# The routed loop of a mixture-of-experts kernel: TensorE's loop over four pairs of slots a turn in place of two

## The chip, the cores and the metric

The kernel runs on one core of a Trainium2 chip. The metric is the device time of one execution in microseconds. The kernel before took 334.71 us, the median of three runs (333.63 to 336.2).

## The reference

One transformer layer on x of shape (4, 1024, 128), in float32: a causal attention with one head, then a feed-forward with two shared experts and two routed ones out of eight for every token.

```python
x = x + attention(layernorm(x), Wk, Wq, Wv)            # causal, one head of 128
x = x + ffn(layernorm(x))
# ffn(xf), xf of shape (4096, 128), hidden size 256:
_ffn(x, w1, w2, w3) = silu(x @ w1.T) * (x @ w3.T) @ w2.T
shared = _ffn(xf, shared expert 0) + _ffn(xf, shared expert 1)
logits = xf @ router_w.T + expert_bias
rw, sel = top_k(logits, 2);  rw = softmax(rw)
out = shared + sum over the two chosen experts e of rw_e * _ffn(xf, expert e)
```

## The kernel before, in words

**Stages.** The attention of the four sequences comes first, with the routing of each 512 tokens worked in between. POOL scatters every token's normalised row twice, once for each chosen expert, into a DRAM buffer `xbuf` that is sorted by expert. Then half of the shared experts' work is done (`up` and `down`, groups 0 to 3), then the routed experts, then the other half of the shared experts; the routed results, scattered by POOL into `ybuf`, are read back and added at the end.

**Slots and pairs.** The routed work is cut into 72 slots of 128 rows. A slot belongs to one expert, which is known only at run time. Two slots are a pair: 36 pairs, numbered p. A step i covers two pairs; there are 18 steps. The experts of the slots that a step needs are packed, three bits each, into one word of a table, `step_wi[i]`; TensorE reads that word into a register (`step_word`, L1116), and `expert` (L1070) shifts and masks it to get the offset of the weights.

**The pipeline of a pair.** SP loads the two slots' rows (`load_slots`, L292: two DMAs into `xg`). TensorE transposes them (`x_transpose`, L1074), ACT copies the upper part of the float32 split (`x_out`), DVE takes the rest (`x_rest`), TensorE multiplies by both up matrices in three products (`e_up`, L1083, through `product`, L892 to L896), ACT applies silu, DVE multiplies (`e_mul`), TensorE transposes the result (`h_transpose`, L1095), ACT copies it (`h_out`), TensorE multiplies by the down matrix (`e_down`, L1103), DVE scales by the routing weight (`y_out`, L815, and for the next pairs `row_meta`, L793), POOL scatters to `ybuf` (`send_y`, L380). All tiles are doubled by the parity of the pair.

**What sets the order.** Each engine runs its own program with its own loop over the steps, and each order is written out by hand. TensorE's loop (L1134) works in one turn on four pairs at different stages: the transposes of one, the up product of the one before, the hidden transposes of the one before that and the down product of the one before that, and then the same a pair further on. Engines wait for each other through semaphores that only count up, so in a loop the target is computed from the loop's register: `done(p)` is p + 4, with p = 2i + off. A wait on TensorE that stands ahead of register work is closed by `alone` (L226), an empty increment of a semaphore (L227 in the trace), so that the sequencer takes the wait before it computes the expert's offset.

```python
def done(n):
    return n + 1 + CREDIT                                  # CREDIT = 3
def alone(eng):
    eng.sem_inc(S["passed"], 1)
def load_slots(i, off):                                    # SP, L292
    p, par = 2 * i + off, off % 2
    sp.wait_ge(S["tx"], done(p - 2))
    sp.wait_ge(S["emeta"], done(p - 2))
    for k in range(2):
        r = sp.value_load(slot_ri[0:1, bass.ds(2 * p + k, 1)], ...)
```

TensorE's loop covers i = 1 to 16; steps 0 and 17 stand outside it. The loops of SP, ACT, POOL (i = 0 to 16) and DVE (i = 1 to 16) also work through one step a turn.

Of the kernel before, what the change touches and what calls it, by code (L numbers as in the profile page):

```python
# [20 lines left out]
def done(n):  # L21

    return n + 1 + CREDIT
# [20 lines left out]
def build(nc, x, small, wall, out, xbuf, ybuf, HID, E):  # L44
# [11 lines left out]
    PAIRS = SLOTS // 2  # L56
# [14 lines left out]
    with ExitStack() as ctx:  # L71
# [97 lines left out]
        def bank(n, cols=512, first=0):  # L169
            return ps[:, n * 512 + first:n * 512 + first + cols]  # L170
# [55 lines left out]
        def alone(eng):  # L226
            eng.sem_inc(S["passed"], 1)  # L227
# [661 lines left out]
        def _(pe):  # L889
            credit(pe, "tx", "eh", "eth", "ey")  # L890

            def product(dst, a_hi, a_lo, b_hi, b_lo):  # L892

                pe.matmul(dst, a_lo, b_hi, start=True, stop=False)  # L894
                pe.matmul(dst, a_hi, b_lo, start=False, stop=False)  # L895
                return pe.matmul(dst, a_hi, b_hi, start=False, stop=True)  # L896
# [173 lines left out]
            def expert(word, off, k):  # L1070

                return bass.ds(pe.snap((word >> (3 * (2 + 2 * off + k))) & 7), 1)

            def x_transpose(i, off):  # L1074
                p, par = 2 * i + off, off % 2
                for k in range(2):
                    pe.wait_ge(s_xg[2 * par + k], (i + off // 2 + 1) * 16)
                pe.wait_ge(S["xlo"], done(p - 1))
                for k in range(2):
                    last = pe.transpose(bank(0, P, k * P), xg[:, 2 * par + k, 0:C], ident[:])  # L1080
                last.then_inc(S["tx"], 1)

            def e_up(i, off, word):  # L1083
                p, par = 2 * i + off, off % 2
                pe.wait_ge(S["xlo"], done(p))
                pe.wait_ge(S["emul"], done(p - 2))
                alone(pe)
                for k in range(2):
                    ex, c = expert(word, off, k), slice(k * P, (k + 1) * P)
                    w = [w_parts[:, NSH:NX, :, s, :][:, ex, :, :].rearrange("p o m c -> p (o m) c") for s in range(2)]  # L1090
                    dst = bank(2 + 2 * par + k).rearrange("p (m c) -> p m c", c=P)
                    last = product(dst, gT_hi[par][:, c], gT_lo[par][:, c], w[0], w[1])
                last.then_inc(S["eh"], 1)

            def h_transpose(i, off):  # L1095
                p, par = 2 * i + off, off % 2
                pe.wait_ge(S["emul"], done(p))
                pe.wait_ge(S["ehT"], done(p - 1))
                for j in range(4):
                    last = pe.transpose(bank(1, P, j * P), ehid[par][:, j * P:(j + 1) * P], ident[:])  # L1100
                last.then_inc(S["eth"], 1)

            def e_down(i, off, word):  # L1103
                p, par = 2 * i + off, off % 2
                pe.wait_ge(S["ehT"], done(p))
                pe.wait_ge(S["eyout"], done(p - 2))
                alone(pe)
                for k in range(2):
                    e = expert(word, off, k)
                    for j in range(2):  # L1110
                        w = w_dn[:, NSH:NX, j * C:(j + 1) * C]
                        last = pe.matmul(bank(6 + par, C, k * C), ehT[par][:, (2 * k + j) * P:(2 * k + j + 1) * P],  # L1112
                                         w[:, e, :].rearrange("p o c -> p (o c)"), start=j == 0, stop=j == 1)
                last.then_inc(S["ey"], 1)

            def step_word(i):  # L1116
                return pe.value_load(step_wi[0:1, bass.ds(i, 1)])
# [5 lines left out]
            word = step_word(0)  # L1123
# [7 lines left out]
            e_up(0, 2, word)  # L1131
            h_transpose(0, 1)
            e_down(0, 0, word)
            with pe.Fori(1, PAIRS // 2 - 1) as i:  # L1134
                word = step_word(i)
                x_transpose(i, 2)
                e_up(i, 1, word)
                h_transpose(i, 0)
                e_down(i, -1, word)
                x_transpose(i, 3)  # L1140
                e_up(i, 2, word)
                h_transpose(i, 1)
                e_down(i, 0, word)
            L = PAIRS // 2 - 1
            word = step_word(L)
            e_up(L, 1, word)
# [49 lines left out]
```

## Time and profile before

| what | value |
|---|---|
| median of three runs | 334.71 us |
| the profiled execution's own time | 334.63 us |
| its span, first to last instruction | 332.8 us |
| mean granted TensorE clock | 0.994 |
| TensorE matmul / weight load busy | 93% / 77% |
| DVE / ACT / POOL busy | 62% / 48% / 46% |

The time of an execution is its span and about 1.8 us around it. Busy shares are means over the whole span. In the rows, PE is TensorE's matmul, PEld its weight load, SP the engine that issues most DMAs. A "q" behind an engine's name (PEldq, DVEq, SPq) marks records of the engine's sequencer: register arithmetic, branches, semaphore waits and DMA issues. They aren't counted as busy. TensorE's sequencer records are listed under PEldq. TensorE's loop ran from about 184.7 us to 286.3 us of the span.

### The profile page before, as it was taken

What the parts mean: (1) busy time and instruction counts of PE and PEld (TensorE: products, weight loads), DVE (VectorE), ACT (ScalarE), POOL (GpSimd) and SP (SyncE); (2) the same over time, 40 slices, a digit from 0 to 9 for tenths busy, and PEclk for the clock granted to TensorE, in tenths of its full rate; (3) what the DMA queues carried; (4) which work ended last, traced back from release to release, by engine and by line L of the source; (5) the groups of instructions that cost most, each with busy time, mean ns of one, the idle gap of its engine ahead of it and who ended that gap; (6) DMA issues with size and microseconds to landing.
All of it is one profiled execution on the core that took longest, in us unless ns stands there. A gap on an engine that the chain in (4) does not pass through costs nothing.

```text
span 332.8 us, 7888 instructions
## 1 busy us (share of the span) xinstructions
PE 309.8 (93%) x2018; PEld 257.4 (77%) x2019; DVE 206.2 (62%) x745; ACT 158.3 (48%) x321; POOL 152.8 (46%) x179
## 2 busy tenths in 40 slices
PE   1989889999999998799999999999999999999995
PEld 1667767786777777688887888888888888888885
DVE  5457769658484756557945555655655555545875
ACT  1695677476645546423323544454444544443320
POOL 6100307385747557374700365566656655670000
PEclk9999999999999999989999999999999999999999
DMA  7912232001101011111321232232223223106962
GB/s 208 314 43 63 64 95 70 31 32 35 48 27 48 25 49 34 33 33 34 106 58 32 64 83 79 84 84 79 79 76 91 79 79 84 39 19 203 296 199 63
DMA packets 36773, 27.14 MB, mean 82 GB/s; under 512 B 4354, under 2 KB 33412, under 8 KB 36752
## 3 DMA queue, kind: packets, MB, share of 16 engines
q1 hardware_dynamic: 32400, 18.40, 20.5%
q0 software_dynamic: 4352, 8.47, 7.6%
q8 instruction: 12, 0.20, 0.3%
q14 instruction: 9, 0.07, 0.1%
HBM read 15.23 MB, written 12.14 MB: 82 GB/s over the span
## 4 chain that ended last, share of the span: by engine, by line
PE 83%; DVE 9%; ACT 3%; issue 2%; POOL 1%; DMA 1%; DVEq 0%
PE ps L894 11%; PE ps L1112 10%; PE ps L896 10%; PE ps L895 10%; PE ps L1037 9%; PE ps L958 8%; PE ps L931 5%; PE ps L1100 5%; PE ps L945 4%; PE ps L1080 3%; PE ps L977 2%; PE ps L913 2%; ACT prob L430 2%; DVE nmax L589 2%; PE ps L917 1%
## 5 line engine op out<-in xcount | busy, mean ns | idle before, releaser
L386 POOL DMA_INDIRECT ybuf<-yrow,yid x72 | 70.8, 983 | 61.6 <-DVE yrow L823 43.4
L365 POOL DMA_INDIRECT xbuf<-xrow,pos x64 | 63.1, 985 | 23.3 <-issue 18.0
L812 DVE TENSOR_TENSOR ehid<-esil,ps 128x512 f32<-128x512 f32 x36 | 24.8, 688 | 36.6 <-ACT esil L535 36.6
L535 ACT ACTIVATE esil<-ps 128x512 f32<-128x512 f32 x36 | 21.5, 597 | 43.8 <-PE ps L896 42.4
L502 ACT ACTIVATE sil<-ps 128x512 f32<-128x512 f32 x32 | 19.1, 599 | 47.9 <-PE ps L896 47.8
L958 PE MATMUL ps<-v_sb,pT 128*128 128x129 f32 x288 | 38.6, 279 | 0.0
L1112 PE MATMUL ps<-w_dn,ehT 128*128 x288 | 38.0, 275 | 0.0
L430 ACT ACTIVATE prob<-ps,nmax 128x128 f32<-128x128 f32 (+7 forms) x32 | 23.7, 742 | 29.1 <-DVE nmax L589 28.9
L372 POOL TENSOR_TENSOR rstd<-veps,mhalf 128x4 f32<-128x4 f32 (+1 forms) x8 | 11.2, 1394 | 55.7 <-DVE veps L616 55.7
L931 PE MATMUL ps<-xT,yT 128*128 128x512 f32 (+3 forms) x96 | 36.2, 487 | 0.0
L958 PEld LDWEIGHTS ps<-v_sb,pT 128*128 128x128 f32 x288 | 34.8, 192 | 0.5 <-ACT pT L439 0.2
L1112 PEld LDWEIGHTS ps<-w_dn,ehT 128*128 128x128 f32 x288 | 35.1, 192 | 0.1
L894 PE MATMUL ps<-w_parts,gT_lo 128*128 x72 | 31.7, 440 | 2.7 <-issue 1.1
L894 PE MATMUL ps<-x2h,w_parts 128*128 128x512 f32 x64 | 28.3, 442 | 2.2 <-issue 2.2
L896 PE MATMUL ps<-w_parts,gT_hi 128*128 x72 | 28.5, 396 | 0.0
L895 PE MATMUL ps<-w_parts,gT_hi 128*128 x72 | 28.3, 393 | 0.0
L589 DVE TENSOR_REDUCE nmax<-ps 128x1 f32<-128x128 f32 (+7 forms) x32 | 23.8, 748 | 4.5 <-PE ps L932 4.5
L598 DVE RECIPROCAL rinv<-ps 128x1 f32<-128x1 f32 x32 | 5.6, 177 | 32.4 <-PE ps L958 32.3
L895 PE MATMUL ps<-x2l,w_parts 128*128 128x512 f32 x64 | 25.7, 401 | 0.0
L896 PE MATMUL ps<-x2h,w_parts 128*128 128x512 f32 x64 | 25.6, 401 | 0.0
L945 PE MATMUL ps<-ident,prob 128*128 128x128 f32 x144 | 21.5, 276 | 3.3 <-ACT prob L430 2.4
L945 PEld LDWEIGHTS ps<-ident,prob 128*128 128x128 f32 x144 | 16.2, 141 | 10.7 <-ACT prob L430 5.2
(135 smaller groups left out, 604.5 us busy)
## 6 DMA issues: line engine op xcount, KB each, us to landing
xg<-xbuf SPq DMA_DIRECT2D x72, 65.0 KB, 1.9
raw<-wall SPq DMA_DIRECT2D x10, 256.0 KB, 2.7
xrow<-ybuf SPq DMA_DIRECT2D x8, 256.0 KB, 5.3
out<-x_all SPq DMA_DIRECT2D x8, 256.0 KB, 2.8
x_all<-x SPq DMA_DIRECT2D x3, 512.0 KB, 7.6
w_dn<-wall SPq DMA_DIRECT2D x1, 1280.0 KB, 8.8
ybuf<-yrow,yid POOLq DMA_INDIRECT x72, 2.3
xbuf<-padrow SPq DMA_DIRECT2D x16, 65.0 KB, 1.8
```

What stands on the lines that cost most here:

```text
L365: pl.indirect_dma_start(out=xbuf, out_offset=bass.IndirectOffsetOnAxis(ap=pos[:, g, n:n + 1], axis=0), in_=xrow[k][b % 2][:, tile, :], in_ ...
L386: pl.indirect_dma_start(out=ybuf, out_offset=bass.IndirectOffsetOnAxis(ap=yid[par][:, k:k + 1], axis=0), in_=yrow[par][:, k, :], in_offset ...
L430: act.activation(prob[k % 2][:, 0:(i + 1) * P], bank(2 * (k % 2), (i + 1) * P), ACT.Exp, bias=nmax[:, n:n + 1]).then_inc(S["prob"], 1)
L589: ve.tensor_reduce(nmax[:, n:n + 1], bank(2 * (k % 2), (i + 1) * P), AXX, ALU.max, negate=True).then_inc(S["nmax"], 1)
L894: pe.matmul(dst, a_lo, b_hi, start=True, stop=False)
L895: pe.matmul(dst, a_hi, b_lo, start=False, stop=False)
L896: return pe.matmul(dst, a_hi, b_hi, start=False, stop=True)
L931: pe.matmul(bank(base, c1 - c0, c0), yT[b % 2][:, q], xT[b % 2][:, c0:c1], start=True, stop=c1 < width)
L945: last = pe.transpose(bank(chunk_bank(c), P, (j - j0) * P), prob[k % 2][:, j * P:(j + 1) * P], ident[:])
L958: last = pe.matmul(bank(6, C + 1), pT[n % 2][:, j * P:(j + 1) * P], v_sb[b % 2][:, j, 0:C + 1], start=j == 0, stop=j == i)
L1037: last = pe.matmul(bank(down_bank(g), C, t * C), hs[g % 2][u][:, t * P:(t + 1) * P], w_dn[:, u // 2, c:c + C], start=u == 0 and t == 0, st ...
L1112: last = pe.matmul(bank(6 + par, C, k * C), ehT[par][:, (2 * k + j) * P:(2 * k + j + 1) * P], w[:, e, :].rearrange("p o c -> p (o c)"), st ...
```

## The change

TensorE's loop has 8 turns in place of 16, and its body holds the old body twice, written for i = 2j + 1 and i = 2j + 2. Nothing else is changed; the other engines' loops stay as they are.

```diff
-            with pe.Fori(1, PAIRS // 2 - 1) as i:
-                word = step_word(i)
-                x_transpose(i, 2)
-                e_up(i, 1, word)
-                h_transpose(i, 0)
-                e_down(i, -1, word)
-                x_transpose(i, 3)
-                e_up(i, 2, word)
-                h_transpose(i, 1)
-                e_down(i, 0, word)
+            with pe.Fori(0, PAIRS // 4 - 1) as j:
+                for i in (2 * j + 1, 2 * j + 2):
+                    word = step_word(i)
+                    x_transpose(i, 2)
+                    e_up(i, 1, word)
+                    h_transpose(i, 0)
+                    e_down(i, -1, word)
+                    x_transpose(i, 3)
+                    e_up(i, 2, word)
+                    h_transpose(i, 1)
+                    e_down(i, 0, word)
```

PAIRS is 36, so the loops are `Fori(1, 17)` and `Fori(0, 8)`.

## Rows read from the trace of the kernel before

**Rows 1.** The page: the span, and busy time of TensorE.

```profile
span 332.8 us, 7888 instructions
PE 309.8 (93%) x2018; PEld 257.4 (77%) x2019; DVE 206.2 (62%) x745; ACT 158.3 (48%) x321; POOL 152.8 (46%) x179
```

**Rows 2.** Waits, 192.6 to 285 us: us in total, times, longest.

```profile
ACT esil L535 <- PE ps L896: 34.2, 28, 1.5
...
POOL ybuf L386 <- DVE yrow L823: 21.6, 23, 1.2
...
PEld ps L894 <- issue: 6.0, 15, 0.4
```

**Rows 3.** Timeline of weight loads, 217.9 to 224.8: start, us, idle before.

```profile
218.16 0.19 PEld L894 LDWEIGHTS ps<-w_parts,gT_lo 128*128 128x128 f32 x1 [0.38 <-issue]
...
221.10 0.19 PEld L894 LDWEIGHTS ps<-w_parts,gT_lo 128*128 128x128 f32 x1
...
223.93 0.20 PEld L1080 LDWEIGHTS ps<-ident,xg 128*128 128x128 f32 x2
224.56 0.19 PEld L894 LDWEIGHTS ps<-w_parts,gT_lo 128*128 128x128 f32 x1 [0.43 <-issue]
```

**Rows 4.** Lines' records, turn 216.54:222.88 (then 222.7:223.4): ns min/median/max, first and last start.

```profile
L1134 PEldq COMPARE_BRANCH  x1: 220/220/220, 216.5 to 216.5; - x1
L1134 PEldq FUSED_REGOPS  x1: 50/50/50, 216.8 to 216.8; - x1
L1134 PEldq ALU_OP  x1: 36/36/36, 222.8 to 222.8; - x1
L1117 PEldq TENSOR_LOAD <-step_wi x1: 300/300/300, 216.9 to 216.9; - x1
L1077 PEldq EVENT_SEMAPHORE  x2: 51/51/51, 217.4 to 220.1; - x2
...
L894 PEldq ALU_OP  x8: 36/36/36, 217.9 to 221.1; - x8
L894 PEldq FUSED_REGOPS  x4: 55/58/60, 218.1 to 221.2; - x4
L1112 PEldq FUSED_REGOPS  x8: 51/53/55, 219.4 to 222.7; - x8
L1112 PEldq ALU_OP  x7: 36/36/36, 219.3 to 222.4; - x7
L227 PEldq EVENT_SEMAPHORE  x4: 51/51/51, 217.7 to 221.7; - x4
...
L1134 PEldq FUSED_REGOPS  x1: 50/50/50, 223.2 to 223.2; - x1
```

**Rows 5.** Waiting records of two lines over the loop, 192 to 285 us.

```profile
L1077 PEldq EVENT_SEMAPHORE  x29: 51/51/51, 194.5 to 283.5; - x29
...
L227 PEldq EVENT_SEMAPHORE  x59: 51/51/51, 192.1 to 283.8; - x59
L227 DVEq EVENT_SEMAPHORE  x59: 50/50/419, 192.3 to 284.3; - x59
```

**Rows 6.** SP's loads of xg, and TensorE's wait for them (223 to 224.2).

```profile
L299 SPq DMA_DIRECT2D xg<-xbuf x1: 333/333/333, 221.5 to 221.5; - x1
...
DMA to landing us min/median/max: 1.8/1.9/2.0
...
L1077 PEldq EVENT_SEMAPHORE  x1: 51/51/51, 223.7 to 223.7; - x1
...
L297 SPq FUSED_REGOPS  x8: 57/106/155, 217.1 to 222.6; - x8
```

**Rows 7.** Code transfers of the run and in 184.8:286.3; the loop's branches, 192 to 285.

```profile
q8 instruction: 12, 0.20, 0.3%
...
q8 instruction: 1, 0.02, 0.1%
...
L1134 PEldq COMPARE_BRANCH  x14: 220/220/233, 197.4 to 279.9; - x14
```

## The prediction

> **What bounds the kernel now.** I read the page first: one core, span 332.8 us, TensorE's matmul row busy 93% [rows 1]. That number tempts one to call the array full, so the next view was who waits for whom inside the routed loop (192.6 to 285 us): every other engine waits for TensorE or for one that does, POOL alone 21.6 us for DVE's `yrow`. TensorE's weight loads wait 6.0 us in 15 stops, always at L894 and always for "issue": for nothing that another engine makes [rows 2]. Fifteen stops in fifteen turns: one a turn, at the turn's edge. The timeline of one turn shows it [rows 3]: from the first weight load of one pair's up product (218.16) to the next pair's (221.10) is 2.94 us, from there to the one after the turn's edge (224.56) 3.46, with an idle stretch of 0.43 before it although the transposes had been loaded at 223.93. Over thirteen turns a turn takes (279.9 - 197.4)/13 = 6.35 us [rows 7] where the array needs 2 x 2.94 = 5.88: it starves for some 0.46 us a turn, 7.4 us in 16 turns. That is also the most that any relief of the issuing side can give while the array's work stays.
>
> What is late is TensorE's sequencer (the records with a "q"). One turn holds 3 records of L1134 (add, branch, fused register operation), 1 table load of 300 ns, 15 of L1112, 12 of L894, 4 of L227, 2 of L1077 [rows 4], and 13 more of the same kinds and lengths on the lines of the other waits and products: 50. Their own time is 2.68 us; the rest of the turn, 3.66 us, is (6.34 - 2.68)/50 = 73 ns a record for taking it and pushing the 80 matmuls and weight loads between. Does the sequencer ever wait for a semaphore? No: all 59 waiting records of TensorE at L227 and all 29 at L1077 last 51 ns, minimum, median and maximum alike, while DVE's on the same line reach 419 ns [rows 5]. So the loop goes at the pace at which one sequencer works through 50 records a turn. A record removed there shortens the kernel, at about its own time plus its taking, until the array or a semaphore is late instead.
>
> **The change part by part.** (1) Eight turns in place of sixteen remove 8 of 16 adds and 8 of the 15 taken branches (8 turns have 7 taken ones and one falling through, as before). Price: the add 36 ns and the branch 220 ns [rows 4] are 256 ns without their taking, 256 + 2 x 73 = 402 ns with the mean one. Read off the starts, add at 222.8 to the next record, L1134's fused one, at 223.2, it is 0.4 us with a rounding of 0.1 [rows 4]. The records between have no matmul to push, so I take 60 ns for taking one and 0.376 us for the two. 8 x 0.376 = 3.0 us; bounds 8 x 0.256 = 2.0 and 8 x 0.402 = 3.2.
>
> On this price a page speaks against the change. The Trainium skill (Advanced Engine Details and Errata, Control Flow Timing) gives some 108 ns to a compare-and-branch, and by it the gain would be near 8 x (0.108 + 0.1) = 1.7 us. The row of this case has 220 ns for the taken one, so the measurement decides.
>
> (2) The table load of 300 ns stays: one for each i, still 16 in all. So do both its address and the waits' target values. Those now hang on 2j+1 and 2j+2 rather than on i. The first half of a turn needs 2j and +1 ahead of the same multiply and add. Fused records hold several such steps: SP's L297 makes an index 2p+k with p = 2i+off in its fused records [rows 6]. I cost the nesting at nothing to +0.02 us a turn. Bounds: every separate record would be 36 + 73 = 0.11 us, and a handful is conceivable; a value shared between the two halves would be as much below nothing. The range keeps -2 to +4 records a turn: -1.8 to +3.5 us.
>
> (3) The matmuls, their order, the semaphores and the loops of ACT, DVE, POOL and SP do not change, and the targets come out the same. Cost nothing; all four wait for TensorE today and follow it [rows 2].
>
> (4) What is late next. At the edge without a branch the next weight load comes 0.376 us sooner; the array's idle stretch there is 0.46, so 0.08 is left and the array does not yet decide. One wait comes close: `x_transpose` needs the two `xg` loads. SP issues the second at 221.5, loads take 1.8 to 2.0 us to land, and TensorE asks at 223.7 [rows 6]: a lead of 0.2 to 0.4. The chain behind it starts at the last down product before the edge ahead (its `ey` lets DVE go through `y_out` and `row_meta`, whose `emeta` releases SP) and ends at this wait, and so holds two edges; with every second branch gone it has 0.376 us less room each time. With a lead of 0.2 to 0.4 and 0.2 us of scatter in landing it will touch now and then. I take off 0.03 us an edge, 0.5 us in all; at worst, a lead of 0.2 each time, 16 x 0.18 / 2 = 1.4 us (a wait in one turn makes room in the next).
>
> Sum: the profiled execution took 334.63 us (span 332.8 and 1.8 around it), beside a median of 334.71. 334.6 - 3.0 + 0.0 + 0.5 = 332.1. Behind the loop the shared experts run on TensorE alone, so the gain is not given back there.
>
> **The rivals.** (a) *The gain is had in part only*: the `xg` load, or some extra register records, eat 1 to 3 us of it. For: the lead of 0.2 to 0.4. Against: landing is steady. Time 333 to 334.7.
>
> (b) *Slower: the branch's target has gone.* The body doubles, from 50 records and 80 array instructions to about 98 and 160. If so long a body no longer stays in the sequencer's memory, each of the 7 taken branches waits for a transfer of code. Price by the nearest row, an `xg` load of 64 KB with 1.9 us to land [rows 6]: 7 x 1.9 - 3.0 = +10.3, so 344.9. It decides from 3.0/7 = 0.43 us a branch. For: the body would have some 258 instructions. Against: code comes in 12 transfers over the run, 0.20 MB, some 16 KB each, and through the 16 turns just one was made [rows 7]; the 14 later branches took 220 ns, at most 233. So the loop of today, wherever the edge of a transfer's piece lies in it, is kept whole.
>
> This is where the Trainium skill speaks against the change most plainly: Runtime: NRT & Kernel Launch, Instruction fetch mechanics, says that code comes in blocks of 256 instructions and that "a taken branch whose target isn't in the current 2-page window forces a DMA fetch of the target page". By it a body of 258 instructions may span three blocks and pay at each branch, which is this rival; for TensorE the same section names a larger memory than two blocks, by which it pays nothing. No row here has a loop that long.
>
> (c) *More than the forecast*: the compiler shares what both halves of a turn need, 2 to 4 records fewer. Gain 3.0 + 8 x 0.22 to 0.44 = 4.8 to 6.5 us (the array's limit is 7.4): 328.1 to 329.8. For: add steps with constants are folded today. Against: multiplied values of two different i are different values.
>
> (d) *Slower through register work*: each i-dependent target computed in two steps, 8 or more records a turn: 8 x 8 x 0.11 = 7.0, less 3.0: 338.6. It decides from 3.0/8/0.11 = 3.4 more records a turn.
>
> **How the numbers follow.** Forecast as summed 0.62, with its own spread of 331.2 to 333.0; (a) 0.20; (b) 0.05; (c) 0.09; (d) 0.04. A measurement of this kernel tells about 1%, 3.3 us, from no change. The forecast lies just inside that: 2.6 us is 0.8%. A fair part of its spread crosses the line, since the three runs of before themselves span 333.6 to 336.2, and (c) all of it: faster by over 1% 0.27; within 1% 0.64; slower by over 1% 0.09, from (b) and (d). The range, 330.4 to 335.2, leaves out (b), (d) and most of (c).
>
> **What would show it.** L1134 has 8 adds and 8 branches, 7 of them at about 220 ns (right) or above 600 (b). The table load L1117 still has 16 in the loop. In a turn there are some 98 records of the sequencer, within 2; 106 would be (d), 94 (c). Turns last about 12.3 us. The weight loads' idle stops at L894 are 0.4 us at seven edges and under 0.1 between them, below the view's threshold, so the group's "issue" falls from 6.0 to near 3. Waiting records at L1077 with more than 51 ns mean that the `xg` load has taken over (a). More than one code transfer in the loop speaks for (b). If the sequencer waits nowhere, holds 98 records and the loop is still not 3 us shorter, then I have the price of a record wrong.

## The result and the profile after

The changed kernel took 332.41 us (median of 10 runs, 330.8 to 334.39) beside 334.8 for the kernel before (10 runs on the same chip, 333.63 to 336.44). The ratio is 0.9918, 95% interval 0.9894 to 0.9942: faster, by 0.8%, and by less than the 1% line of the prediction. The forecast was 332.1 in a range of 330.4 to 335.2.

Both medians mix executions with different mean granted clocks. In a session of 35 executions the kernel before took 333.4 to 334.3 us at 1.0, 334.4 to 335.0 at 0.993 to 0.995 and 336.0 to 337.1 at 0.989 or 0.99. At 0.992 to 0.995 its median is 334.75 and that of the changed kernel 332.59, so the gain at a like clock is 2.2 us. In the profiles of both kernels the granted clock is 0.86 from 138 to 150 us and 1.00 from 184 to 290; the routed loop is at 1.00 in all twelve profiles, so its own length can be compared between them. One execution of 337.52 us, of the kernel `unrolled` below, was in a slower state and is left out of its median.

The page of the changed kernel, against [rows 1]: the span is 2.0 us shorter, with the same busy time on every engine within half a microsecond. Nothing became cheaper on the array.

```profile
span 330.8 us, 7872 instructions
PE 309.3 (94%) x2018; PEld 257.2 (78%) x2019; DVE 205.9 (62%) x745; ACT 158.1 (48%) x321; POOL 152.7 (46%) x179
```

7872 instructions are 16 fewer than before, eight adds and eight branches. Three rows follow: the records of the loop's own line in the changed kernel, from 184 to 290 us; then the table loads from 180 to 300 us, in the kernel before and in the changed one:

```profile
L1134 PEldq ALU_OP  x8: 36/36/36, 197.7 to 284.2; - x8
L1134 PEldq COMPARE_BRANCH  x8: 83/215/234, 197.7 to 284.3; - x8
```

```profile
L1117 PEldq TENSOR_LOAD <-step_wi x17: 297/301/317, 184.8 to 286.4; - x17
```

```profile
L1117 PEldq TENSOR_LOAD <-step_wi x17: 298/301/313, 185.0 to 284.5; - x17
```

Seventeen table loads in both: that of each step in the loop and that of the step behind it. From the first of them to the last is the length of the loop, and this one row is the best measure of it: 101.6 us before, 99.5 after. So the loop gave 2.1 us, which is all of the 2.0 by which the span is shorter. A turn has 98 records (one add, one branch and 2 x 48 of the rest). After the first two turns it took (284.3 - 210.1)/6 = 12.37 us:

```profile
L1134 PEldq COMPARE_BRANCH  x7: 83/215/220, 210.1 to 284.3; - x7
```

Two turns of before took 2 x 6.35 = 12.69 [rows 7]. The steady gain is 0.32 us a turn of the new kind, 8 x 0.32 = 2.6 us. The timeline of the changed kernel's weight loads shows where it comes from, against [rows 3]:

```profile
217.80 0.19 PEld L894 LDWEIGHTS ps<-w_parts,gT_lo 128*128 128x128 f32 x1
...
220.75 0.19 PEld L894 LDWEIGHTS ps<-w_parts,gT_lo 128*128 128x128 f32 x1
...
223.64 0.20 PEld L1080 LDWEIGHTS ps<-ident,xg 128*128 128x128 f32 x2
224.27 0.19 PEld L894 LDWEIGHTS ps<-w_parts,gT_lo 128*128 128x128 f32 x1 [0.43 <-issue]
```

The load at 217.80 is the first behind an edge without a branch, and carries no idle stretch; 224.27 comes behind a branch and still has 0.43. In the waits from 192.6 to 284 us the stops halve, 15 to 8, against [rows 2]; and a small row that was not there before has come up, at L1080, the transposes of `xg`:

```profile
PEld ps L894 <- issue: 3.1, 8, 0.4
...
PEld ps L1080 <- issue: 0.6, 2, 0.4
```

**Where 0.5 us of the 2.6 went.** The changed kernel's third step (i = 2, the second one of the loop) is long: in its profile 7.2 us, where the others of the loop take 5.9 to 6.5. TensorE's sequencer has taken its last record of L1112 at 194.2, and the waiting record behind it, for an `xg` load, starts at 194.9:

```profile
L1112 PEldq FUSED_REGOPS  x2: 46/53/60, 194.0 to 194.2; - x2
...
L1077 PEldq EVENT_SEMAPHORE  x1: 51/51/51, 194.9 to 194.9; - x1
```

Two things are to be seen. The sequencer stood for 0.66 us, beyond the shortest gap at this place. And the record of this wait is 51 ns long, as all others: it started 28 ns after the load's last part had landed (194.92). The length of such a record says nothing of the wait; the gap ahead of it does. That takes away the proof that the prediction drew from [rows 5]. Its claim had to be shown otherwise. The gaps are one way: summed over the 32 waits for `xg` in the loop, beyond the shortest, they are 0.3 us in the kernel before and 1.4 us in the changed one. The experiments are another.

### The profile page after: what moved, and what is told of

Read it like the earlier page. It is cut to its first block, busy times and chain, and to the rows that moved or that the text cites. A ratio compares the mean times of both kernels' runs of the same rounds, so it can differ in the third digit from the quotient of the medians.

```text
span 330.8 us, 7872 instructions
## 1 busy us (share of the span) xinstructions
PE 309.3 (94%) x2018; PEld 257.2 (78%) x2019; DVE 205.9 (62%) x745; ACT 158.1 (48%) x321; POOL 152.7 (46%) x179
## 4 chain that ended last, share of the span: by engine, by line
PE 83%; DVE 9%; ACT 3%; issue 2%; POOL 1%; DMA 1%; DVEq 0%
PE ps L894 11%; PE ps L896 10%; PE ps L1112 10%; PE ps L895 10%; PE ps L1037 9%; PE ps L958 8%; PE ps L931 5%; PE ps L1100 5%; PE ps L945 4%; PE ps L1080 3%; PE ps L913 2%; PE ps L977 2%; ACT prob L430 2%; DVE nmax L589 2%; PE ps L917 1%
## 5 line engine op out<-in xcount | busy, mean ns | idle before, releaser
L1112 PE MATMUL ps<-w_dn,ehT 128*128 x288 | 38.0, 275 | 0.0
L1112 PEld LDWEIGHTS ps<-w_dn,ehT 128*128 128x128 f32 x288 | 35.1, 192 | 0.1
```

## The experiments

All times are medians. Ratios are to the kernel before in the same session, with their 95% interval. The column "like clock" is the median of the executions with a granted clock of 0.992 to 0.995, with their number. As a single step of 1 us is near what the runs can tell, the length of the loop in the profile (first to last table load) stands beside each. The kernel before had a median of 334.8 in the sessions of all kernels but the last two, and 334.36 in theirs (334.34 at like clock).

| kernel | us | ratio (interval) | like clock, us (executions) | loop, us |
|---|---|---|---|---|
| before | 334.8 | 1 | 334.75 (20) | 101.6 |
| changed | 332.41 | 0.9918 (0.9894 to 0.9942) | 332.59 (6) | 99.5 |
| changed_again | 333.3 | 0.9939 (0.9898 to 0.9981) | 332.59 (3) | 99.8 |
| three_records | 336.59 | 1.0045 (1.0018 to 1.0072) | 336.14 (7) | 102.6 |
| four_steps | 333.25 | 0.9941 (0.9912 to 0.9971) | 332.96 (6) | 99.3 |
| meta_early_before | 334.49 | 0.9991 (0.9963 to 1.0018) | 334.39 (8) | 101.6 |
| meta_early_after | 332.68 | 0.9947 (0.9917 to 0.9976) | 332.35 (7) | 99.4 |
| four_steps_meta_early | 331.45 | 0.988 (0.9838 to 0.9922) | 330.45 (3) | 97.4 |
| unrolled | 333.03 | 0.9933 (0.9885 to 0.9981) | 334.51 (3) | 99.1 |
| unrolled_meta_early | 329.49 | 0.9824 (0.9782 to 0.9866) | 328.6 (3) | 95.9 |
| code_shifted | 333.3 | 0.9966 (0.9937 to 0.9995) | 332.74 (7) | 99.9 |
| code_shifted_meta_early | 331.6 | 0.9916 (0.9881 to 0.9951) | 331.6 (4) | 98.6 |

**changed_again: the changed kernel a second time.** 

> The changed kernel itself, unchanged, beside the others on one chip: 332.4, 0.992 of the kernel before, by every theory.

It came out at 333.3, 0.9939, where 0.9918 had been measured first. Half of its six executions were at a granted clock of 0.99; the other three have the median of the first session's, 332.59. Between the medians of the table, differences of about a quarter of a per cent can come from this mix of clocks alone.

**three_records: is it the sequencer?** Three empty semaphore increments stand where the second branch used to be.

```diff
-                for i in (2 * j + 1, 2 * j + 2):
+                for half, i in enumerate((2 * j + 1, 2 * j + 2)):
+                    for _ in range(3 * half):
+                        alone(pe)
                     word = step_word(i)
```

> The changed kernel with three empty semaphore increments on TensorE (as `alone` makes) between the two halves of a turn, where the second branch used to be. Theory (any record of the sequencer costs its time and its taking, whatever it is): 3 x 0.10 to 0.15 = 0.3 to 0.45 us a turn, 8 turns: 2.4 to 3.6 us over the changed kernel, 334.8 to 336.0, so no better than before the change. Rival (what was saved is the jump itself, a record of no work runs beside the matmuls): 332.4 as the changed kernel.

Measured: 336.59 us, slower than the kernel before (ratio 1.0045, interval above 1) and 3.3 to 4.2 above the two medians of the changed kernel. The expected time, 334.8 to 336.0, was passed by 0.6 us; the step over the changed kernel is 3.6 at like clock, the upper end of the expected 2.4 to 3.6. The table loads of its loop:

```profile
L1117 PEldq TENSOR_LOAD <-step_wi x17: 298/301/313, 186.9 to 289.5; - x17
```

The loop is 102.6 us, 3.1 longer: 3.1/8/3 = 0.13 us for a record that does no work. The array's program is the same to the matmul. So TensorE's sequencer sets the pace of this loop, and the jump has nothing special: with its add it costs as much as three such records. The rival falls.

**four_steps: further the same way, and does a long body lose its code?** The loop has four turns of four steps, some 514 instructions a turn.

```diff
-            with pe.Fori(0, PAIRS // 4 - 1) as j:
-                for i in (2 * j + 1, 2 * j + 2):
+            with pe.Fori(0, PAIRS // 8) as j:
+                for i in (4 * j + 1, 4 * j + 2, 4 * j + 3, 4 * j + 4):
```

> TensorE's loop over eight pairs a turn (four steps), 4 turns in place of the changed kernel's 8; nothing else. Theory (the loop goes at the pace of TensorE's sequencer, a taken branch and its add cost 0.376 us): 4 more edges without a branch, so up to 1.5 us under the changed kernel (332.4), near 330.9; less if the xg load, whose lead is used up at some edges of the changed kernel, decides more often: then 331.5 to 332.4 and the waits at L1077 come late. Rival (code leaves the sequencer's memory when the body is long): the body has now some 514 instructions; each of 3 taken branches waits 1.9 us or more, 336 or above, and the code transfers in the loop are more than one.

```profile
L1134 PEldq ALU_OP  x4: 36/36/36, 211.8 to 286.1; - x4
L1134 PEldq COMPARE_BRANCH  x4: 83/218/234, 211.9 to 286.2; - x4
...
q8 instruction: 2, 0.03, 0.1%
```

The branches back over four steps took 215 to 234 ns, as those over one, and the loop had two code transfers, one more than before: rival (b) of the prediction is refuted, also at twice the length of the change. But the further 1.5 us did not come: the loop is 99.3 us where 99.5 less 1.5 was hoped for. The sequencer now stands ahead of the `xg` waits: by the sum of the gaps it lost 2.8 us there in this profile, against 1.4 in the changed kernel and 0.3 in the kernel before. That is the smaller outcome of the first theory in kind; its 331.5 to 332.4 us was missed (333.25, and 332.96 at like clock).

**meta_early_before and meta_early_after: is it the `xg` load?** On DVE, `row_meta` of the next pair goes ahead of `y_out`. It reads only `xg`, which TensorE has already transposed by then, and its semaphore releases SP's next loads. In the changed kernel, from 184 to 284 us, that release is what SP waits for:

```profile
SPq L295 <- DVE wts L801: 14.9, 23, 1.2
```

The same move in both kernels (not shown: `row_meta(1, 2)` goes ahead of the loop, and the last turn is written out):

```diff
             with ve.Fori(1, ...) as i:
-                row_meta(i, 2)
                 x_rest(i, 2)
                 e_mul(i, 1)
+                row_meta(i, 3)
                 y_out(i, -1)
-                row_meta(i, 3)
                 x_rest(i, 3)
                 e_mul(i, 2)
+                row_meta(i + 1, 2)
                 y_out(i, 0)
```

> The kernel before with the same move of row_meta on DVE. Theory: TensorE's sequencer never waited for xg there, so nothing changes: 334.8, within 0.3 us. Rival (the xg load or the release of SP held the loop before as well): 1 us or more less.

> The changed kernel with DVE's row_meta of the next pair one place earlier, ahead of y_out, so that SP's loads are released before the down product is done. Theory (at some edges of the changed kernel the xg load is what TensorE waits for): the lead of the load grows by 0.5 us or more, the waits are gone, turns of 12.30 us in place of 12.31 to 12.44: 0.3 to 0.7 us less than the changed kernel, near 331.9. Rival (the differences between turns have another cause): 332.4, unchanged.

In the kernel before it changes nothing: ratio 0.9991, loop 101.6 us to the tenth. So `xg` did not hold TensorE there, which is what the prediction had called on [rows 5] for. In the changed kernel the turns behind the first two became shorter and even, (284.1 - 210.4)/6 = 12.28 us after 12.37:

```profile
L1143 PEldq COMPARE_BRANCH  x7: 83/215/220, 210.4 to 284.1; - x7
```

12.28 is 0.41 us under the 12.69 of two old turns; the edge without a branch gives all of its price there. The time did not follow (332.68, where 331.9 was expected, and 99.4 us for the loop): its third step was longer still, 7.55 us. One load for that step, issued at 191.7, took 3.6 us to land, where the median of the others is 1.9:

```profile
L299 SPq DMA_DIRECT2D xg<-xbuf x1: 333/333/333, 191.7 to 191.7; - x1
...
DMA to landing us min/median/max: 3.6/3.6/3.6
```

That the move pays is shown only one step on:

**four_steps_meta_early.** Both edits together.

> Four steps a turn with row_meta ahead of y_out. Four steps a turn alone took as long as two because the xg load was late more often (in its profile 2.8 us of the loop). Theory: with the load released earlier the further 1.5 us are had: sequencer work of 6.06 us a step, 331.0. Rival (what holds four steps a turn is something else, such as more code transfers): 332.5 to 333.3, as four steps a turn alone.

331.45 us (expected 331.0), ratio 0.988, and 97.4 us for the loop, 1.9 less than four steps a turn alone. The sequencer's stands ahead of the `xg` waits fell from 2.8 to 0.9 us. Behind the first turn, the step with the branch takes 6.32 us, those without it 5.91 to 5.95, which is the array's 5.88 and hardly more. The two edits need each other: beyond two steps a turn, fewer branches gave nothing while the load was late, and the earlier load gave nothing while the sequencer was.

**unrolled and unrolled_meta_early: no loop on TensorE.**

```diff
-            with pe.Fori(0, PAIRS // 4 - 1) as j:
-                for i in (2 * j + 1, 2 * j + 2):
+            if True:
+                for i in range(1, PAIRS // 2 - 1):
```

> TensorE's steps 1 to 16 written out, no loop; the other engines as they are. No branch, no add, and the waits' targets are constants, so about ten fused or add records a step go too; a step's sequencer work falls under the 5.88 us that the array needs. Theory with the xg chain as the next bound (its lead was used up in the changed kernel at 6.15 us a step): steps of some 6.1 us, 1.5 us or so under the changed kernel, 331. Theory without it (the array decides): 5.9 us a step, 4.5 us under it, 328. Rival (code must be fetched all the way, 7 more transfers, and they hold the sequencer or the loads): no gain or slower, 332.4 and more.

> The unrolled kernel with DVE's row_meta ahead of y_out, which releases SP's loads earlier. If the xg chain is what holds the unrolled kernel, this one comes near the array's 5.88 us a step: 16 x (6.2 - 5.9) = 4.8 under the changed kernel, 327.6 to 328.5, and clearly under the unrolled one. If the array or the code transfers hold it, both unrolled kernels take the same time.

Unrolled alone gains nothing over the changed kernel (333.03 us beside 333.3 in the same session, with three executions at like clock scattered from 332.49 to 334.53; loop 99.1). Expected were 331 with `xg` as the next bound and 332.4 or more by the rival. Yet its sequencer has a good deal less to do. The waits from 190 to 280 us name the transposes of `xg`, once with the DMA itself as releaser, and TensorE's waiting records ahead of them (L1078, from 184 to 284 us) have become long:

```profile
PE ps L1080 <- issue: 1.7, 3, 0.9
DVE yid L822 <- POOLq L393: 1.7, 3, 0.8
PEld ps L1080 <- issue: 1.6, 2, 1.1
POOL ybuf L386 <- DMA ybuf<-yrow,yid: 1.2, 4, 0.3
PEld ps L1080 <- DMA xg<-xbuf: 0.5, 1, 0.5
...
L1078 PEldq EVENT_SEMAPHORE  x32: 51/172/1801, 184.2 to 280.5; - x32
```

These records wait for two semaphores, DVE's `xlo` and that of one `xg` load. Twenty of the 32 are longer than 60 ns, 10.7 us in all beyond 51 ns each, and each of the twenty ends 34 or 35 ns after the last part of its load has landed. So `xg` holds this kernel. The longest ends at 260.00; its load, issued at 256.9, had 15 parts there by 258.83 and the last at 259.97, and a code transfer ran from 257.35 to 258.75. This kernel has seven code transfers in its loop, so the rival (code transfers hold the loads) is true of this one record; how much of the 10.7 us is theirs was not tried.

With `row_meta` early it takes 329.49 us, ratio 0.9824, and is the fastest of all: 5.3 us under the kernel before, 6.1 at like clock. Its loop is 95.9 us, 6.0 a step, and the long records hold 4.3 us in place of 10.7. I had expected 327.6 to 328.5. What is late in it now is DVE, which waits for POOL to have its scatters done, 4.8 us after the 1.7 of the unrolled kernel:

```profile
POOL ybuf L386 <- issue: 16.9, 39, 0.8
...
DVE yid L822 <- POOLq L393: 4.8, 7, 1.2
```

This reaches TensorE. At 223.65 its sequencer had stood for 0.74 us; the `xg` load had been there since 222.78, and DVE's `x_rest` (`xlo`) ended at 223.61:

```profile
L1087 PEldq EVENT_SEMAPHORE  x1: 51/51/51, 223.7 to 223.7; - x1
...
L806 DVE TENSOR_TENSOR gT_lo<-ps,gT_hi x1: 414/414/414, 223.2 to 223.2; 128x256 fp32r<-128x256 f32 x1
```

Of the 5.8 us that the sequencer stood ahead of these records in this profile (4.1 in unrolled), 5.4 end within 0.03 us of such an `xlo`.

**code_shifted and code_shifted_meta_early: the long third step.** The one 16 KB code transfer in the loop of the changed kernel began at 192.65 us. The `xg` load that TensorE waited for until 194.9 had 15 of its 16 parts there by 194.06; the last came at 194.92. The test moves the transfer: 35 empty increments ahead of TensorE's first wait, where it waits for `smalls` anyway.

```diff
+            for _ in range(35):
+                alone(pe)
             pe.wait_ge(s_small, 16)
```

> The changed kernel with 35 empty semaphore increments on TensorE ahead of its first wait, where it waits for `smalls` until 7 us anyway. They cost nothing there; they move every later instruction by 35, and so the moment at which the one code transfer of the loop is made (192.0 to 192.7 us in the profiles of the changed kernel, in its third step, which takes 7.2 to 7.6 us where the others take 6.0 and 6.35). Theory (that transfer shares a DMA engine with a part of an xg load, and TensorE waits for the late part): the transfer comes 1 to 3 us earlier, the long step moves or goes, up to 1 us less than the changed kernel, 331.5 to 332.5. Rival (the third step is long for a reason of its own, such as the start of POOL's scatters): the third step takes 7.2 us or more again, wherever the transfer is.

> The same 35 increments in the changed kernel with row_meta ahead of y_out, whose third step took 7.55 us. Theory (code transfer): the long step moves with the transfer or goes, 0.5 to 1 us less than without the shift. Rival: it stays where it is and as long.

The transfer came at 189.5 us. Counted from the loop's first table load (185.0 in the changed kernel, 184.0 here), it came 2.1 us earlier. The load with the late part is now another one, of the other parity; and TensorE waits for it at another place, between the fused record at 190.4 and the waiting one at 191.8 (the line is L1077, moved by two):

```profile
L1079 PEldq FUSED_REGOPS  x1: 42/42/42, 190.4 to 190.4; - x1
L1079 PEldq EVENT_SEMAPHORE  x1: 51/51/51, 191.8 to 191.8; - x1
```

The last part landed at 191.76, the others by 190.38. So the end of the wait moved with the transfer, by 2.1 us too, and that is for the theory. But it moved only from the second half of the third step into its first: that step still took 7.7 us, which is what the rival was written to say. The wait did not become shorter either, so the time is no better (0.9966), and the forecast of up to 1 us less was wrong. With `row_meta` early, where the loads have more room, the shift made the long step vanish: its first steps take 6.24, 6.48 and 6.12 us, its loop 98.6 us in place of 99.4, its time 331.6 in place of 332.68 (the intervals of the two ratios overlap).

The landings of all profiles settle more than this test. In the twelve loops, 579 loads of `xg` have all their 16 landings in the trace. In 555 of them the last part came at most 0.24 us behind the 15th, in 24 it came 0.4 to 1.7 us behind. Of these 24, 23 were under way while a 16 KB code transfer ran; the other one, in code_shifted_meta_early, met an 8 KB code transfer of another queue. The cost of a code transfer is chance: TensorE's sequencer lost nothing when the late part was not waited for, and about 0.5 to 1.3 us when it was. In the kernel before it fell at 197.9 us, made one part 1.0 us late and held nobody.

## Why the prediction was right

**The bound.** TensorE's sequencer, not its array, set the pace: shown by three_records. The count was right: 98 records a turn, sixteen fewer in all, no others added. The proof offered for "it never waits", [rows 5], was not one, as the 51 ns record behind a stand of 0.66 us shows. For the same reason the prediction's sign for rival (a), records at L1077 of more than 51 ns, could not have shown it. The claim itself stands, by meta_early_before and by the gaps ahead of the `xg` waits, 0.3 us in the whole loop of the kernel before.

**Part 1, the price of an edge, 0.376 us.** Where no load is late, in the later turns of meta_early_after, the edge gave 0.41. By the figure that the Trainium skill (Advanced Engine Details and Errata, Control Flow Timing) has for a compare-and-branch, the gain was estimated at 1.7 us, 0.2 an edge. The taken branches stayed at 215 to 234 ns here and the edge gave twice that estimate, so the row was the better guide.

**Part 2, the nesting at nothing.** Right: the first fused record of a turn grew from 50 to 68 ns. A turn has 98 records, so the 2j and the +1 cost none of their own.

**Part 4, what is late next.** Right in kind, and half the size. The `xg` load was named as next and 0.5 us taken off for it; the gaps ahead of its waits grew by 1.1 us, from 0.3 to 1.4. Some 0.66 of that is the one long stand at the code transfer, which was not foreseen. The steady turns lost 0.41 - 0.32 = 0.09 us each to late loads, 0.04 to 0.05 for each of a turn's two edges, where 0.03 had been taken off.

**The sum.** By the profiles it should have read 8 x 0.41 - 1.1 = 2.2, against 3.0 - 0.5 = 2.5 as forecast; the loop gave 2.1. So the price of the edges was put 0.3 us too low and the late loads 0.6 too low, and the two errors partly cancel: the nearness of 332.1 to 332.41 owes something to luck. The second median, 333.3, is 1.2 us above the forecast, and within the range.

**The rivals.** (a) is partly true: late loads ate 1.1 us, which is the least that it priced, and the second median lies in its 333 to 334.7, the first below. (b), the code lost, is refuted by four_steps: a body of some 514 instructions came back in 215 to 234 ns. Of the two readings of the Trainium skill (Runtime: NRT & Kernel Launch, Instruction fetch mechanics) the larger memory for TensorE agrees with that and the 2-page window doesn't. (c) and (d) did not happen: no record was shared or added.

**What stays open.** Why the code transfer starts when it does, 1.7 us into a step here and just behind a branch before, wasn't tried. Nor was the price of the transfer measured by itself. That it delays a part of a load rests on their meeting in 23 of 24 cases and on the wait that moved with it; in what way the two collide is not shown. And part of the third step's length may have another cause: it is the longest of the loop in every kernel here but unrolled_meta_early, by little in the kernel before (6.50 us, where later steps take 6.35).

## What to carry to other kernels

A row that says 93% busy for TensorE doesn't say what sets its pace: look in the timeline for idle stretches that end by "issue" at a fixed place of a loop, count the sequencer's records in a turn, and price each at 0.10 to 0.15 us, a table load and a taken branch at 0.3 to 0.4. Before such records are taken away, ask which transfer has the least room and give it more in the same edit: in this kernel the loop unrolled alone gained 1.8 us by the medians, no more than two steps a turn, and the load's release moved alone nothing, and both together 5.3 us. A longer stretch of code can be paid for elsewhere as well: the unrolled loops had seven code transfers each where the kernel before had one, and most of them met a load of which one part came late.

## What the runs showed of the hardware that was not expected

A waiting record of TensorE's sequencer with one semaphore is 51 ns long whether it waited 1.3 us (code_shifted, the gap ahead of 191.8) or not at all. One with two semaphores can be long: up to 1801 ns in unrolled, where it started before the `xg` load had landed and ended 35 ns after. But it is 51 ns long in unrolled_meta_early at 223.65, behind a stand of 0.74 us. So a short record does not show that nothing was waited for; the gap ahead has to be read too.

An empty semaphore increment costs 0.13 us of a loop that goes at the sequencer's pace (three_records), a third of a taken branch with its add.

While a transfer of 16 KB of code runs, one part of a 64 KB load can land 0.9 us (changed kernel) to 1.7 us (meta_early_after) behind the other 15.
